# Moving a row-mean chain behind the first matmul group, and a layer norm without joins between tiles

**Profiler page.** How to read it: one execution, slowest core, us unless ns; L and a number is a source line. 1 busy time by engine, 2 the same in 40 slices (tenths; PEclk the granted TensorE clock), 3 DMA queues, 4 the chain that set the end, 5 groups by cost and what they waited for, 6 DMA issues and landing times.

```text
span 7545.3 us, 64004 instructions; the slowest of 8 cores (7505.2 to 7545.3 us)
## 1 busy us (share of the span) xinstructions
PE 5265.5 (70%) x23468; PEld 2354.9 (31%) x23468; DVE 1826.4 (24%) x2707; ACT 2183.7 (29%) x3687; POOL 227.6 (3%) x433
## 2 busy tenths in 40 slices
PE   2887777677366657677776776597776776555777
PEld 1542112122142235455454553361121221212323
DVE  4731211212432511121211213422112112510101
ACT  1254444443220101001010011245444444133332
POOL 0000000000000010000000000000000000000000
PEclk6985555556568888888888887795555555677888
DMA  1110000000013247737377472010000000011223
GB/s 46 24 19 5 0 0 0 0 0 0 1 29 60 52 76 124 130 69 133 73 129 134 71 130 45 15 21 12 0 0 0 0 0 0 0 23 27 42 35 96
DMA packets 59580, 306.60 MB, mean 41 GB/s; under 512 B 7536, under 2 KB 7936, under 8 KB 29456
## 3 DMA queue, kind: packets, MB, share of 16 engines
q0 software_dynamic: 57952, 285.67, 21.6%
q1 hardware_dynamic: 1328, 16.84, 0.6%
HBM read 579.65 MB, written 8.39 MB: 78 GB/s over the span
## 4 chain that ended last, share of the span: by engine, by line
PE 63%; DVE 13%; DMA 11%; ACT 6%; issue 5%; DVEq 1%; POOL 0%; ACTq 0%; POOLq 0%; PEldq 0%
PE ps L684 12%; PE ps L663 12%; DVE ps L712 6%; PE ps L535 4%; PE ps L1343 4%; DMA arena<-wu_s 4%; DMA arena<-wd_s 4%; PE ps L1116 3%; PE ps L1249 3%; PE ps L1404 3%; PE ps L1176 2%; PE ps L1179 2%; PE ps L1210 2%; PE ps L515 2%; DMA arena<-wsu_s 1%
## 5 line engine op out<-in xcount | busy, mean ns | idle before, releaser
L671 ACT ACTIVATE arena<-ps,mnegc 128x1024 bf16<-128x1024 f32 x1024 | 1088.7, 1110 | 786.9 <-PE ps L663 786.8
L684 PE MATMUL ps<-arena 128*65 128x512 bf16 x2048 | 969.2, 630 | 0.0
L663 PE MATMUL ps<-arena 64*128 64x512 bf16 x2048 | 953.9, 615 | 13.2 <-ACT arena L726 8.7
L712 DVE RECIPROCAL ps<-ps 1x1024 f32<-1x1024 f32 x64 | 419.8, 6560 | 1848.7 <-ACT arena L671 1739.8
L1176 PE MATMUL ps<-arena 128*128 128x256 bf16 x2048 | 506.8, 293 | 189.3 <-DMA arena<-wu_s 178.4
L1179 PE MATMUL ps<-arena 128*128 128x256 bf16 x2048 | 505.8, 293 | 0.0
L720 PE MATMUL ps<-arena,one 1*64 1x512 bf16 x128 | 65.7, 614 | 628.4 <-ACT arena L715 628.4
L684 PEld LDWEIGHTS ps<-arena 128*65 128x65 bf16 x2048 | 283.2, 162 | 670.1 <-issue 669.6
L535 PE MATMUL ps<-wbuf,arena 128*128 128x256 bf16 x3072 | 403.2, 275 | 46.9 <-DMA rows<-bqkv 46.7
L663 PEld LDWEIGHTS ps<-arena 64*128 64x128 bf16 x2048 | 209.0, 124 | 712.1 <-issue 708.1
L1210 PE MATMUL ps<-arena 128*128 128x512 bf16 x1024 | 295.7, 455 | 182.1 <-DMA arena<-wd_s 166.8
(11 more groups left out here) (175 smaller groups left out, 4882.6 us busy)
## 6 DMA issues: line engine op xcount, KB each, us to landing
arena<-wg_s POOLq DMA_DIRECT2D x64, 1024.0 KB, 10.1
arena<-wu_s POOLq DMA_DIRECT2D x64, 1024.0 KB, 15.3
arena<-wd_s POOLq DMA_DIRECT2D x64, 1024.0 KB, 9.4
arena<-wsd_s POOLq DMA_DIRECT2D x64, 256.0 KB, 3.8
wbuf<-w_s POOLq DMA_DIRECT2D x64, 256.0 KB, 3.8
arena<-w_s POOLq DMA_DIRECT2D x16, 1024.0 KB, 7.9
arena<-wsg_s POOLq DMA_DIRECT2D x8, 1024.0 KB, 9.1
arena<-wsu_s POOLq DMA_DIRECT2D x8, 1024.0 KB, 13.4
```

The source lines that it names most:

```text
L663: qh=qh: e.matmul(pss[:, half * 512:(half + 1) * 512], kt[off:off + 64, ts(kc)], qt[off:off + 64, qh * 1024 + half * 512:qh * 1024 + (half ...
L671: etok = b.emit("scalar", lambda e, pss=pss, pi=pi: e.activation(s.p_t[pi][:], pss, AF.Exp, bias=s.mneg_col[:]), inc=s.SS)
L684: pvb=pvb: e.matmul(self.PS[0:DH + 1, pvb + half * 512:pvb + (half + 1) * 512], s.v_tm[kc][:, h * (DH + 1):(h + 1) * (DH + 1)], s.p_t[pi][ ...
L712: trc = b.emit("vector", lambda e, pvb=pvb: e.reciprocal(self.PS[0:1, 1024:2048], self.PS[DH:DH + 1, pvb:pvb + 1024]), inc=s.VS)
```

**Old kernel.**

- time before, median of 2: 7553.11 us (7548.82 to 7557.4)
- the profiled execution: 7546.82 us, span 7545.3 us on the slowest core
- spans of the 8 cores: 7505.2 to 7545.3 us
- TensorE matmuls busy: 5265.5 us (70%)
- VectorE busy: 1826.4 us (24%)
- ScalarE busy: 2183.7 us (29%)
- granted TensorE clock, mean of core 4: 0.708
- chain that ended last: PE 63%, DVE 13%, DMA 11%, ACT 6%, issue 5%

**Reference program.**

```python
def _layernorm(x, axis=-1, eps=1e-5):
    m = jnp.mean(x, axis=axis, keepdims=True)
    v = jnp.var(x, axis=axis, keepdims=True)
    return (x - m) / jnp.sqrt(v + eps)
...
def _binarize(w):
    alpha = jax.lax.stop_gradient(jnp.mean(jnp.abs(w), axis=1, keepdims=True))
    bw = alpha * jnp.sign(w)
    return w + jax.lax.stop_gradient(bw - w)
bw1 = _binarize(w1)                      # w1: 4096 x 1024
h = jnp.einsum('bsd,hd->bsh', x, bw1) + b1
h = jax.nn.gelu(h, approximate=False)
bw2 = _binarize(w2)                      # w2: 1024 x 4096
out = jnp.einsum('bsh,dh->bsd', h, bw2) + b2
...
x = x + _L1_ffn_ref(_layernorm(x, axis=-1), ...)
```

**Modification.** In the layer norm the join moves from the end of every tile to the end of all four, and single waits guard the PSUM banks and the staging buffers. In `l1ffn` the alpha chain moves from between abs and sign to behind the first group of matmuls of the block (`t2 == 0`), for w1 and for w2 alike; what it computes is the same.

```diff
@@ -338,11 +338,11 @@
             col = slice(tt * 512, (tt + 1) * 512)
             ps_m = self.bank(0, parts=1)
             ps_q = self.bank(1, parts=1)
+            b.wait("tensor", self._ln_ps_g)
             mm_tok = None
             for i in range(DC):
                 st0, st1 = s.xbf_st[i % 2], s.xsq_st[i % 2]
-                if i >= 2:
-                    b.wait("vector", self._ln_g.get(i % 2))
+                b.wait("vector", self._ln_g.get(i % 2))
...
@@ -389,6 +389,7 @@
             b.emit("vector", lambda e, ps_q=ps_q: e.reciprocal(ps_q, ps_q))
             b.drain("vector")
             trr = b.emit("vector", lambda e, ps_q=ps_q: e.tensor_copy(s.rrow, ps_q), inc=s.VS)
+            self._ln_ps_g = trr
...
             bc_m, bc_r = self.bank(2), self.bank(3)
+            b.wait("tensor", self._ln_bc_g)
             b.emit("tensor", lambda e, bc_m=bc_m: e.matmul(
                 bc_m, s.ones[0:1, :], s.mrow, start=True, stop=True))
             tb1 = b.emit("tensor", lambda e, bc_r=bc_r: e.matmul(
                 bc_r, s.ones[0:1, :], s.rrow, start=True, stop=True), inc=s.TS)
             b.wait("vector", tb1)
+            ap_tok = None
             for i in range(DC):
                 b.emit("vector", lambda e, i=i, col=col, bc_m=bc_m: e.tensor_sub(
                     s.xln[i][:, col], s.x_fm[i][:, col], bc_m))
                 b.drain("vector")
-                b.emit("vector", lambda e, i=i, col=col, bc_r=bc_r: e.tensor_mul(
-                    s.xln[i][:, col], s.xln[i][:, col], bc_r))
+                ap_tok = b.emit("vector", lambda e, i=i, col=col, bc_r=bc_r: e.tensor_mul(
+                    s.xln[i][:, col], s.xln[i][:, col], bc_r),
+                    inc=(s.VS if i == DC - 1 else None))
                 b.drain("vector")
-            b.join()
+            self._ln_bc_g = ap_tok
+        b.join()
...
@@ -1303,32 +1308,6 @@
                 if ph == 0:
                     ta = b.emit("scalar", lambda e, wbuf=wbuf: e.activation(
                         absb[:, 0:1024], wbuf[:, 0:1024], AF.Abs), inc=s.SS)
-                    b.wait("tensor", ta)
-                    b.wait("tensor", self._l1a_g)
...
-                        start=True, stop=True), inc=s.TS)
-                    b.wait("scalar", tcl)
-                    ac = b.emit("scalar", lambda e, j=j: e.copy(
-                        s.a1col[:, j:j + 1], self.PS[0:128, 1664:1665]), inc=s.SS)
-                    self._l1a_g = ac
                 tsg = b.emit("scalar", lambda e, wbuf=wbuf, sdst=sdst: e.sign(
                     sdst[:, 0:1024], wbuf[:, 0:1024]), inc=s.SS)
...
@@ -1345,6 +1324,34 @@
                             start=(dc == 0), stop=(dc == DC - 1)),
                             inc=(s.TS if dc == DC - 1 else None))
                     sg[half] = mt
+                    if t2 == 0 and ph == 0:
+                        b.wait("tensor", ta)
+                        b.wait("tensor", self._l1a_g)
+                        psa = self.PS[0:1, 1024:1536]
+                        tm = None
+                        for hh in range(2):
+                            tm = b.emit("tensor", lambda e, psa=psa, hh=hh: e.matmul(
+                                psa, s.ones[:, 0:1], absb[:, hh * 512:(hh + 1) * 512],
+                                start=(hh == 0), stop=(hh == 1)),
+                                inc=(s.TS if hh == 1 else None))
+                        b.wait("vector", tm)
+                        vred = b.emit("vector", lambda e, psa=psa: e.tensor_reduce(
+                            self.PS[0:1, 1536:1664],
+                            psa.rearrange("p (a c) -> p c a", a=4), AX.X, ALU.add),
+                            inc=s.VS)
+                        b.wait("scalar", vred)
+                        tsc = b.emit("scalar", lambda e: e.activation(
+                            arow[:], self.PS[0:1, 1536:1664], AF.Copy,
+                            scale=1.0 / D), inc=s.SS)
+                        b.wait("tensor", tsc)
+                        tcl = b.emit("tensor", lambda e: e.matmul(
+                            self.PS[0:128, 1664:1665], arow[:], s.ones_f[0:1, 0:1],
+                            start=True, stop=True), inc=s.TS)
+                        b.wait("scalar", tcl)
+                        ac = b.emit("scalar", lambda e, j=j: e.copy(
+                            s.a1col[:, j:j + 1], self.PS[0:128, 1664:1665]), inc=s.SS)
+                        b.drain("scalar")
+                        self._l1a_g = ac
                     b.wait("scalar", mt)
                     hcol = slice(t2 * 512, (t2 + 1) * 512)
                     ht = b.emit("scalar", lambda e, psh=psh, j=j, hcol=hcol: e.activation(
@@ -1406,6 +1387,34 @@
                             start=(j == 0), stop=(j == HID1 // 128 - 1)),
                             inc=(s.TS if j == HID1 // 128 - 1 else None))
                     sg[half] = mt
+                    if t2 == 0 and ph == 0:
+                        b.wait("tensor", ta)
+                        b.wait("tensor", self._l1a_g)
+                        psa = self.PS[0:1, 1024:1536]
+                        tm = None
+                        for hh in range(8):
+                            tm = b.emit("tensor", lambda e, psa=psa, hh=hh: e.matmul(
+                                psa, s.ones[:, 0:1], absb[:, hh * 512:(hh + 1) * 512],
...
+                        ac = b.emit("scalar", lambda e, dcb=dcb: e.copy(
+                            s.a2col[:, dcb:dcb + 1], self.PS[0:128, 1664:1665]), inc=s.SS)
+                        self._l1a_g = ac
+                    b.wait("vector", self._l1a_g)
                     b.wait("vector", mt)
                     et = b.emit("vector", lambda e, psd=psd, dcb=dcb: e.tensor_scalar(
                         tmpf[:], psd, s.a2col[:, dcb:dcb + 1], s.b2col[:, dcb:dcb + 1],
...
```

More of the change, by code:

```diff
@@ L1408, in l1ffn @@
                     sg[half] = mt
+                    if t2 == 0 and ph == 0:
[6 more added lines that the diff above has]
+                                psa, s.ones[:, 0:1], absb[:, hh * 512:(hh + 1) * 512],
+                                start=(hh == 0), stop=(hh == 7)),
+                                inc=(s.TS if hh == 7 else None))
+                        b.wait("vector", tm)
+                        vred = b.emit("vector", lambda e, psa=psa: e.tensor_reduce(
+                            self.PS[0:1, 1536:1664],
+                            psa.rearrange("p (a c) -> p c a", a=4), AX.X, ALU.add),
+                            inc=s.VS)
+                        b.wait("scalar", vred)
+                        tsc = b.emit("scalar", lambda e: e.activation(
+                            arow[:], self.PS[0:1, 1536:1664], AF.Copy,
+                            scale=1.0 / HID1), inc=s.SS)
+                        b.wait("tensor", tsc)
+                        tcl = b.emit("tensor", lambda e: e.matmul(
+                            self.PS[0:128, 1664:1665], arow[:], s.ones_f[0:1, 0:1],
+                            start=True, stop=True), inc=s.TS)
+                        b.wait("scalar", tcl)
+                        ac = b.emit("scalar", lambda e, dcb=dcb: e.copy(
+                            s.a2col[:, dcb:dcb + 1], self.PS[0:128, 1664:1665]), inc=s.SS)
+                        self._l1a_g = ac
+                    b.wait("vector", self._l1a_g)
                     b.wait("vector", mt)
@@ L1451, in _prog_init2 @@
     self._ln_g = {}
+    self._ln_ps_g = None
+    self._ln_bc_g = None
     self._sh_g = {}
```

**Effect.** New time over old: 0.9894, so faster.

The changed kernel takes 7478.27 us (median of 11 runs, 7459.6 to 7553.46) against 7556.77 us before (10 runs): ratio 0.9894, 95% interval 0.9854 to 0.9933. It is about 1.1% faster, 78.5 us, where 40 us were forecast. Some runs of every kernel are slower, with a lower granted clock on one die or on both; the ratio is that of the fast runs, and stages are read on cores that show none of it. The profiled execution spans 7461.4 us on its slowest core, core 4, against 7545.3 us before, 83.9 us less.

The account below looks back on a forecast made before the run. In both changed places the engines were taken to stand in one serial chain; 9 (w1) + 27 (w2) + 4 (layer norm) = 40 us off 7553 gave about 7513 us, 8 times in 10 between 7490 and 7540.

Parts of the forecast that it names:

- The w1 step: First half of last feed-forward network: only the row-mean chain's final copy and a handoff leave the path, 0.3 us, 32 times, 9 us.
- The w2 step: Same first half: the next block's abs and sign run under the second 32 matmuls; 3.9 us go, seven times, 27 us.
- abs and sign just fit under the second 32 matmuls: w2 step: abs and sign, 3.62 us each, fit under matmuls of about 8.5 us; a few us may stay.
- the assumption that the matmuls keep their mean duration: w2 step: the second 32 matmuls were put at about 8.5 us, by that step's 0.27 us each.
- a stop in mid-step: w2 steps: lowers TensorE's granted clock, costing some 64 us, about 7577 us; slower by over 2% had chance 0.01.
- The layer norm: Join between tiles left VectorE idle for 0.30 us; removing twelve interior joins gives 3.6 us.

**Why the prediction was wrong.**

The forecast was 7513 us, 40 us below the kernel before, in a range from 7490 to 7540 us; measured were 7478.27 us, 78.5 us below. The direction and the places were right, the size was half, because the sum held no term for TensorE's clock.

The main cause of the measured gain is that sign no longer waits behind the row-mean chain, which shortens TensorE's pauses, and that this pays twice: once as time no longer stood still, once as a higher granted clock for the matmuls that remain. Of the 73.6 us won in the w1 and w2 stages of the first half, 38.3 us are waiting (13.5 and 24.8 us) and 35.3 us are shorter matmul time (16.0 and 19.3 us), with the granted clock up from 0.76 to 0.83 and from 0.84 to 0.97. With the old order kept, every wait left in, and matmuls added into the pauses, the w2 stage fell from 199.5 to 179.1 us and the w1 stage from 359.0 to 328.3 us: the clock alone can be worth that. With the pause between w2 steps put back to 4.14 us by one more ScalarE pass, the stage took 199.4 us at a clock of 0.86 in place of 155.4 us, 28.4 us more of waiting and 15.5 us more of matmul time. That it is sign's place in the queue, and not the chain's new place, is shown by the kernel before with sign put ahead of the chain and nothing else moved: 302.9 and 146.1 us for the two stages, where the changed kernel has 329.5 and 155.4 us.

Point by point:

- **The w1 step, 9 us, was mis-sized; measured 29.5 us.** The prediction said that only the final copy and a handoff leave the path, 0.3 us in each of 32 steps. The waiting bore that out roughly: TensorE stood 1.97, 1.30 and 1.35 us in a step before and 2.91 and 1.30 us after, 0.41 us less, 13 us in all. The chain costs less between the groups than I took (2.17 us, not 2.6 to 2.7): I read its price from a step in which it took 0.35 us longer than in the median one, and the next matmuls start 0.16 us ahead of its final copy. The other 16.0 us are clock, a term that the sum did not have.
- **The w2 step, 27 us, was right as waiting and lacked the clock.** Waiting fell by 24.8 us: the wait for sign went from 4.02 to 0.55 us, seven times. That abs and sign just fit under the second 32 matmuls nearly held: they took 7.38 us from the start of abs to the next big matmul, the matmuls 7.08 us and not the 8.5 us forecast from their mean. The missing 19.3 us came from the clock, as the first 32 matmuls of a step went from about 9.5 to 7.07 us, in all steps but the first.
- **The step that failed is the assumption that the matmuls keep their mean duration.** It put the clock at nothing in the sum; measured were 35.3 us in the two stages, most of the 43.9 us by which the profiled gain, 83.9 us, exceeds the forecast. The prediction named the clock only as a danger: that a stop in mid-step would lower it and cost 64 us, 7577 us in all. The stop in mid-step is there, 1.30 us of idle time behind the eight matmuls with ones, and the clock stayed at full level from 6958 to 7098 us. The stop that had lowered it was the one between steps, which the change nearly removed. Its weight could be read ahead: the second half's w2 stage, with the same 512 big matmuls and no chain, ran at 0.97 in the trace of the kernel before, and the first half's at 0.84. Its 512 matmuls kept TensorE busy for 113.1 us, those of the first half for 132.3 us, so an estimate from these rows was 19 us. For w1 the same difference, 178.1 less 157.3 us, gives an estimate of 21 us, against 16.0 us measured.

```profile
L1404 PE MATMUL ps<-arena 128*128 128x512 bf16 x512 | 132.3, 427 | 32.1 <-ACT arena L1392 32.1
```

- **The layer norm, 3.6 us, was near: 5.8 us** on core 4, from first cast to last apply of all four. The 0.30 us of idle time at each join is gone. The rest was not taken apart, and this part of the change was not run alone.

The Trainium skill, "TensorE: Matmul & The Clock Gate", section "HAM oscillation — how this bites in real kernels", describes loops in which a wait in each tile throws the clock back in every tile and advises a loop that keeps TensorE fed. The run with the pause put back agrees: 9.39 us for the 32 matmuls behind it, against 7.07 us.

How the pauses of the w1 step (1 to 3 us each) map to the level granted next is not settled; the runs show only what each arrangement got.

**What to carry to other kernels.**

Where an engine in order makes both a side value and the operand that the next matmuls need, put the operand first. Here moving only sign ahead of the alpha chain, with the chain left where it was, took the two stages from 359.0 and 199.5 us to 302.9 and 146.1 us, more than moving the chain did (329.5 and 155.4 us). When a pause of TensorE goes in a stage whose granted clock lies between the levels, price the matmuls that stay at the clock of a stage that runs without the pause, and add that to the waiting. Read the price of a step from the median of all steps and not from one.

**What the runs showed of the hardware beyond that.**

Matmuls that nobody reads, put into pauses, made a stage faster without removing any wait: with 128 of them the w1 stage was 30.7 us shorter. The clock of the whole stage was then 0.83, as in the changed kernel, but the 512 big matmuls took 145.8 us and there 168.1 us. Part of the half clock fell on the added matmuls instead, which took 432 and 503 ns each in this stage (means of the two places), against 380 ns for 12 of the 14 in a w2 step. And the granted clock alone does not rank two arrangements: with sign put first the w1 stage ran at 0.78, below the changed kernel's 0.83, and was 26.6 us shorter, since far less of it is waiting (104.8 us, read on core 5, whose records hold all 640 matmuls, against 135.0 us).
